# Mixture-of-experts output product over two steps with the weights stationary, and a second layer norm shared among the engines

**Profiler page.** One profiled execution on the slowest core, in us unless ns is written; L12 is line 12 of the kernel. 1 busy time (PEld: TensorE's weight loads), 2 busy tenths in 40 slices (PEclk: granted clock), 3 DMA queues, 4 the chain that ended last, 5 costly groups with the idle time before them and its releaser, 6 DMA issues.

```text
span 502.8 us, 24264 instructions
## 1 busy us (share of the span) xinstructions
PE 367.6 (73%) x10097; PEld 273.0 (54%) x10097; DVE 423.3 (84%) x2699; ACT 244.5 (49%) x413; POOL 187.5 (37%) x335
## 2 busy tenths in 40 slices
PE   5979856736567787786987796789788786945564
PEld 3445543313445566574757564666577466845464
DVE  2458985997999899999999999997999999798405
ACT  2897574765354425652654454435454652223104
POOL 1023350442244461538072626351744446423210
PEclk9979955978567678876878697668777967755759
DMA  8800000000000000000000000000000000000001
GB/s 247 175 1 1 2 0 0 1 3 0 3 4 3 4 5 3 3 5 25 3 3 26 5 2 5 24 5 2 6 25 5 2 4 27 3 5 5 25 4 43
DMA packets 7662, 8.96 MB, mean 18 GB/s; under 512 B 896, under 2 KB 6912, under 8 KB 7424
## 3 DMA queue, kind: packets, MB, share of 16 engines
q1 hardware_dynamic: 6976, 7.34, 5.3%
q10 hardware_dynamic: 576, 0.07, 0.1%
HBM read 5.31 MB, written 2.10 MB: 15 GB/s over the span
## 4 chain that ended last, share of the span: by engine, by line
PE 54%; issue 16%; DVE 12%; ACT 5%; ACTq 0%; DVEq 0%
PE psum L966 17%; PE psum L992 17%; PE psum L976 10%; PE psum L943 8%; DVE idx L671 3%; DVE vals L662 1%; ACT L469 1%; DVE picked L711 1%; PE psum L951 1%; PE psum L935 1%; ACT arena L469 1%; DVE arena L742 1%; DVE top L678 1%; DVE arena L746 1%; ACT sims L416 0%
## 5 line engine op out<-in xcount | busy, mean ns | idle before, releaser
L966 PE MATMUL psum<-arena 64*64 64x16 f16 x8192 | 98.2, 184 | 79.0 <-issue 70.6
L966 PEld LDWEIGHTS psum<-arena 64*64 64x64 f16 x8192 | 92.0, 125 | 104.4 <-issue 94.4
L307 POOL TENSOR_TENSOR arena<-arena 128x512 f32<-128x512 f32 x60 | 78.5, 1331 | 48.6 <-DVE arena L746 30.1
L992 PE MATMUL psum<-ko,arena 64*128 64x128 f32 x1024 | 88.8, 349 | 4.0 <-issue 2.8
L461 ACT ACTIVATE arena<-psum 128x1024 f32<-128x1024 f32 x32 | 32.7, 1022 | 115.1 <-PE psum L966 115.1
L992 PEld LDWEIGHTS psum<-ko,arena 64*128 64x128 f32 x1024 | 85.9, 261 | 4.9 <-issue 4.6
L671 DVE FIND_INDEX8 idx<-vals,sims 128x8 uint32<-128x32 f32 x512 | 82.7, 184 | 0.0
L976 PE MATMUL psum<-x1T,trn 128*64 128x256 f32 x512 | 65.6, 413 | 19.3 <-ACT arena L469 19.3
L742 DVE TENSOR_TENSOR arena<-iota,listsT 128x4096 f16<-128x4096 f16 x32 | 74.7, 2333 | 3.4 <-PE psum L966 3.4
L976 PEld LDWEIGHTS psum<-x1T,trn 128*64 128x64 f32 x512 | 35.4, 146 | 48.4 <-ACT arena L469 30.8
L286 POOL TENSOR_SCALAR zscaled<-zinv 128x16 f32<-128x16 f32 x14 | 3.6, 254 | 145.9 <-DVE arena L746 144.1
(11 more groups left out here) (125 smaller groups left out, 511.3 us busy)
## 6 DMA issues: line engine op xcount, KB each, us to landing
x<-in_L_attn_x_dram SPq DMA_DIRECT2D x8, 256.0 KB, 4.5
out_dram<-nat SPq DMA_DIRECT2D x7, 256.0 KB, 2.5
ko<-in_L_ffn_key_out_dram SPq DMA_DIRECT2D x2, 512.0 KB, 9.1
nat<-in_L_ffn_key_in_dram SPq DMA_DIRECT2D x2, 256.0 KB, 9.1
nat<-in_L_ffn_keys_dram SPq DMA_DIRECT2D x2, 128.0 KB, 4.9
out_dram<-nat SPq DMA_DIRECT2D x2, 128.0 KB, 1.7
nat<-in_L_attn_W_delta_dram SPq DMA_DIRECT2D x1, 64.0 KB, 3.2
nat<-in_L_attn_W_in_dram SPq DMA_DIRECT2D x1, 64.0 KB, 3.1
```

Source lines behind the costliest of these rows:

```text
L307: pool.tensor_tensor(values[:, js], p[:, js], values[:, js], ALU.mult).then_inc(s["a_done"], 1)
L966: end = pe.matmul(psum[64 * e:64 * e + 64, at:at + NJ], hotx[rows, g, :, e], hotw[rows, part, g, :, e], start=(part == 0), stop=(part == 1))
L992: end = pe.matmul(y_base(m)[:, e, m % 2], gl[rows, m % GL, j, :], ko[rows, j, :], start=(j == 0), stop=(j == NJ - 1))
```

**Starting point.**

| What | Value |
|---|---|
| time, median of 3 runs | 508.08 us (505.86 to 510.47) |
| profiled execution, its own time | 504.58 us |
| its span | 502.8 us |
| mean granted TensorE clock | 0.759 |
| TensorE matmuls (PE) busy | 367.6 us, 73% |
| VectorE (DVE) busy | 423.3 us, 84% |
| ScalarE (ACT) busy | 244.5 us, 49% |
| GpSimd (POOL) busy | 187.5 us, 37% |
| chain of waits that ended last | PE 54%, issue 16%, DVE 12%, ACT 5% |

**Task.**

```python
def _L0_ffn_ref(inputs, gamma, beta, w_q, keys, key_in, key_out):
    x = inputs.reshape(b * n, d)
    xn = (x - mean(x, 0)) * rsqrt(var(x, 0) + BN_EPS) * gamma + beta
    q = (xn @ w_q.T).reshape(b, n, 2, h, kd).transpose(2, 0, 1, 3, 4)
    sim = einsum('pbnhd,hkpd->pbnhk', q, keys)
    s, i = top_k(sim, 8)
    all_scores = (sx[..., :, None] + sy[..., None, :]).reshape(b, n, h, 64)
    all_idx = (ix[..., :, None] * nk + iy[..., None, :]).reshape(b, n, h, 64)
    scores, pk = top_k(all_scores, 8)
    idx = take_along_axis(all_idx, pk, -1)
    o = einsum('bnd,bnhkd->bnhk', inputs, key_in[idx])
    o = gelu(o, approximate=False) * softmax(scores, -1)
    return einsum('bnhk,bnhkd->bnd', o, key_out[idx])

x = layernorm(x + attn(x))
x = layernorm(x + ffn(x))
```

**Patch.** The output product is computed once for two steps: key_out is the stationary operand, the weighted values of both steps move past it (256 columns), and the result is transposed. ScalarE copies it out of PSUM, and TensorE turns it back. For the first five quads TensorE adds the residual in the same accumulation, by a matmul of the identity with x1, and ScalarE takes the statistics of the second layer norm: a copy with a running sum, then squares with a running sum. The last three quads keep residual and statistics on VectorE. The input products and their GELU move to the even steps, the output products are done in the odd ones. At the end, quad 6 goes through the new product, its turn back stands behind the last scatter, and the last two steps keep the old product. The order of the last evacuations, norms and weighings changes with it. New semaphores and buffers are left out of the diff.

```diff
@@ -43,7 +43,7 @@
     SW = 2 * P
     NI, NJ = 64, 16
     GL = 6
-    GELU_STEP = (0,) + tuple(range(1, NS - 2, 2))
+    GELU_STEP = tuple(range(0, NS, 2))
     JR = NJ // 2
     assert D == P and KD == P and NK == 32 and H == 8 and NE == NI * NJ
 
@@ -164,7 +171,7 @@
             xn_done sim_mm sims_ready vals_done idx_done ixf_done cand_done top_done dif_done ex_done
             lo_done code_done dt_done sgn_done hi_done hi_copied picked_done exk_done codes_done z_done zinv_done zs_done
             wk_done whi_done wlo_done conv_done lists_mm lists_evac hoty_done hot_done
-            p_mm p_evac g_mm gelu_done a_done a_tail y2_mm zf_done st2_done mv2_done sd2 rstd2_done nmr2_done
+            p_mm p_evac g_mm gelu_done a_done a_tail yt_mm yt_evac y2_mm zf_done st2_done mv2_done sd2 rstd2_done nmr2_done
             out_done stored""".split()
         s = {n: sem(n) for n in names}
 
@@ -172,8 +179,15 @@
 
             return 0 if m * 2 + hf in (2 * NS - 5, 2 * NS - 3, 2 * NS - 1) else b_p
 
+        def y_quad(q):
+
+            return y_other if q == NCH - 2 else y2
+
+        def y_turned(q):
+            return bank(4 if q == NCH - 2 else 6).rearrange("p (n d) -> p n d", n=CH)
+
         def y_base(m):
-            return y_other if m in (NS - 4, NS - 3, NS - 1) else y2
+            return y_last if m == NS - 1 else y2
 
         W_GROUPS = ((0, 4), (4, 5), (5, 9), (9, 13), (13, 17))
 
@@ -321,12 +335,13 @@
                     weigh(NS - 4, 1)
                 candidate_codes(m)
                 over_eighth(m)
-            pool.wait_ge(s["hot_done"], 2 * NS - 3)
+            pool.wait_ge(s["hot_done"], 2 * NS - 4)
             for hf in range(2):
                 weigh(NS - 3, hf)
+            pool.wait_ge(s["hot_done"], 2 * NS - 3)
+            weigh(NS - 2, 0)
             pool.wait_ge(s["hot_done"], 2 * NS)
-            for hf in range(2):
-                weigh(NS - 2, hf)
+            weigh(NS - 2, 1)
 
         @block.scalar
         def _(act):
@@ -461,7 +476,7 @@
                 act.activation(dst, src, ACT.Copy, scale=1.0 / W_SCALE).then_inc(s["p_evac"], 1)
 
             def gelus(q):
-                wait(act, "y2_mm", q * 2 - 4)
+                wait(act, "yt_mm", q - 2)
                 for r in range(JR):
                     if r == 2:
                         signs(GELU_STEP[q])
@@ -470,11 +485,35 @@
                                    b_g[r % 2].rearrange("p (j m w) -> p j m w", j=2, m=2), ACT.Gelu).then_inc(
                                        s["gelu_done"], 1)
 
+            def y_out(q):
+                wait(act, "yt_mm", q + 1)
+                wait(act, "y2_mm", q)
+                act.activation(yT, y_quad(q), ACT.Copy).then_inc(s["yt_evac"], 1)
+
+            def stats2(q):
+                act.wait_ge(s["y2_mm"], q + 1)
+                wait(act, "out_done", q)
+                for t in range(CH):
+                    end = act.activation(zf[:, t, :], y_turned(q)[:, t], ACT.Copy, accum_out=sum2[:, t:t + 1])
+                end.then_inc(s["zf_done"], 1)
+                act.wait_ge(s["zf_done"], q + 1)
+                wait(act, "nmr2_done", q)
+                act.mul(neg2[:, :], sum2[:, :], -1.0 / D).then_inc(s["st2_done"], 1)
+                act.wait_ge(s["st2_done"], q + 1)
+                for t in range(CH):
+                    end = act.activation(dump[:, t, :], zf[:, t, :], ACT.Square, bias=neg2[:, t:t + 1],
+                                         accum_out=sq2[:, t:t + 1])
+                end.then_inc(s["mv2_done"], 1)
+
             def spread2(q):
                 wait(act, "mv2_done", q + 1)
                 wait(act, "nmr2_done", q)
                 wait(act, "out_done", q)
-                act.activation(rstd2[:, :], mv2[:, :, 1], ACT.Sqrt, bias=eps[:, 0:1]).then_inc(s["sd2"], 1)
+                if q < NCH - 3:
+                    act.activation(rstd2[:, :], sq2[:, :], ACT.Sqrt, bias=eps[:, 0:1], scale=1.0 / D).then_inc(
+                        s["sd2"], 1)
+                else:
+                    act.activation(rstd2[:, :], mv2[:, :, 1], ACT.Sqrt, bias=eps[:, 0:1]).then_inc(s["sd2"], 1)
 
             def norm_out(q):
                 wait(act, "nmr2_done", q + 1)
@@ -507,6 +546,8 @@
                 if m >= 2:
                     lists_out(m - 2)
                 exps(m)
+                if m >= 6 and m % 2 == 0:
+                    stats2(m // 2 - 3)
                 if m == NS - 1:
                     p_out(m - 3, 1)
                 if m >= 1:
@@ -520,6 +561,8 @@
                     sims_out(m + 1)
                 if m + 2 < NS:
                     normed(m + 2)
+                if m == NS - 1:
+                    y_out(NCH - 3)
                 if m >= 1:
                     convert(m - 1)
                 if m == NS - 1:
@@ -528,21 +571,25 @@
                     gelus(GELU_STEP.index(m))
                 else:
                     signs(m)
-                if m >= 5 and m % 2:
-                    spread2(m // 2 - 2)
+                if 5 <= m < NS - 1 and m % 2:
+                    y_out(m // 2 - 2)
                 if m >= 6 and m % 2 == 0:
+                    spread2(m // 2 - 3)
+                if m >= 7 and m % 2:
                     norm_out(m // 2 - 3)
             p_out(NS - 3, 0)
+            p_out(NS - 3, 1)
             high_copied(NS - 1)
-            p_out(NS - 3, 1)
+            p_out(NS - 2, 0)
             convert(NS - 1)
             lists_out(NS - 1)
-            p_out(NS - 2, 0)
-            norm_out(NCH - 3)
+            y_out(NCH - 2)
             p_out(NS - 2, 1)
             p_out(NS - 1, 0)
+            spread2(NCH - 3)
+            p_out(NS - 1, 1)
+            norm_out(NCH - 3)
             spread2(NCH - 2)
-            p_out(NS - 1, 1)
             norm_out(NCH - 2)
             for u in range(2):
                 spread2_half(u)
@@ -750,13 +797,8 @@
 
             def residual(q):
                 wait(dve, "out_done", q)
-                wait(dve, "y2_mm", q * 2 + 2)
-                if q == NCH - 3:
-                    dve.wait_ge(s["lists_evac"], NS - 1)
-                dve.tensor_tensor(zf.rearrange("p (m e) d -> p m e d", e=2),
-                                  y_base(2 * q).rearrange("p e m d -> p m e d"),
-                                  x1[:, q * CH:(q + 1) * CH, :].rearrange("p (m e) d -> p m e d", e=2),
-                                  ALU.add).then_inc(s["zf_done"], 1)
+                wait(dve, "y2_mm", q + 1)
+                dve.tensor_tensor(zf, y_turned(q), x1[:, q * CH:(q + 1) * CH, :], ALU.add).then_inc(s["zf_done"], 1)
                 wait(dve, "zf_done", q + 1)
                 for t in range(CH):
                     end = dve.bn_stats(st2[:, t, :], zf[:, t, :])
@@ -772,6 +814,12 @@
                 wait(dve, "rstd2_done", q + 1)
                 dve.scalar_tensor_tensor(out=nmr2[:, :], in0=mv2[:, :, 0], scalar=-1.0, in1=rstd2[:, :],
                                          op0=ALU.mult, op1=ALU.mult).then_inc(s["nmr2_done"], 1)
+
+            def scales_here(q):
+                dve.wait_ge(s["sd2"], q + 1)
+                dve.reciprocal(rstd2[:, :], rstd2[:, :]).then_inc(s["rstd2_done"], 1)
+                dve.wait_ge(s["rstd2_done"], q + 1)
+                dve.tensor_tensor(nmr2[:, :], neg2[:, :], rstd2[:, :], ALU.mult).then_inc(s["nmr2_done"], 1)
 
             def halves_here(m):
                 dve.wait_ge(s["lists_mm"], m)
@@ -799,10 +847,8 @@
                     hots_of(m - 2, 0)
                     if m < NS - 1:
                         sums_of(m - 1)
-                    if m >= 5 and m % 2:
-                        residual(m // 2 - 2)
-                    if m >= 6 and m % 2 == 0:
-                        scales(m // 2 - 3)
+                    if m >= 7 and m % 2:
+                        scales_here(m // 2 - 3)
                     hots_of(m - 2, 1)
             hots_of(NS - 2, 0)
             pack(NS - 1)
@@ -810,14 +856,13 @@
             weights_and_codes(NS - 1)
             halves_here(NS - 1)
             hots_of(NS - 2, 1)
-            scales(NCH - 3)
             for hf in range(2):
                 hots_of(NS - 1, hf)
...
                 n = slice(2 * u, 2 * u + 2)
                 dve.wait_ge(s["out_done"], NCH - 1)
-                dve.wait_ge(s["y2_mm"], NS - 1 + u)
+                dve.wait_ge(s["y2_mm"], NCH + u)
                 dve.tensor_tensor(zf[:, n, :], y_base(NS - 2 + u)[:, :, u], x1[:, T - 4 + 2 * u:T - 2 + 2 * u, :],
                                   ALU.add).then_inc(s["zf_done"], 1)
                 dve.wait_ge(s["zf_done"], NCH + u)
@@ -837,16 +882,18 @@
                 dve.scalar_tensor_tensor(out=nmr2[:, n], in0=mv2[:, n, 0], scalar=-1.0, in1=rstd2[:, n],
                                          op0=ALU.mult, op1=ALU.mult).then_inc(s["nmr2_done"], 1)
 
-            residual(NCH - 2)
+            residual(NCH - 3)
             dve.wait_ge(s["gelu_done"], NCH * JR)
             for hf in range(2):
                 if hf == 1:
```

(66 more changed lines are left out.)

**Predicted.** It took VectorE (29.1 of 30 us) and TensorE (24.3 us of matmuls) as full in the steady stretch. 508 - 5 (five pairs) - 4 (end) = 499 us; it predicted 499.5, between 490 and 509.

**Effect.** Slower: a run takes 3.0% more time than it did.

The changed kernel takes 521.79 us (median of 10 runs, 517.84 to 525.09), the kernel before 506.89 us beside it: a ratio of 1.0304, with a 95% interval of 1.0258 to 1.0349. It is 14.9 us slower. The profiled execution spans 518.6 us, 15.8 more than before.

What follows compares the result with a forecast made beforehand.

Steps and rivals of the forecast that it cites:

- a gain of about 1 us a pair of steps: Steady stretch: lighter VectorE and evenly spread input and output products save about 1 us a pair, 5 us over five pairs.
- 4 us of gain in the end: End: 2.0 us of residual before the next one-hots go, and 2 us are saved behind the last scatter.
- TensorE's work for two steps to be about 0.6 us less: TensorE, two steps: about 4.1 us saved on the output product, 3.5 us added by the turn back.
- The output product was taken at 7.4 us: TensorE, two steps: output product falls from 11.6 to 7.4 us, priced from the input product of equal matmul number and width.
- The turn back was taken at 3.5 us: TensorE, two steps: 16 added matmuls of 128 columns at 0.22 us each, together 3.5 us.
- VectorE's 2 us a pair: VectorE, two steps: sum, statistics and aggregation go, 2.0 us, and with them its waiting for the product.
- the even spread of input and output products: Odd and even steps: spreading these products evenly, together with the lighter VectorE, gains about 1 us a pair.
- Behind the last scatter: End: leftover product and residual no longer stand before the closing products; 2 us saved.
- The way to the other side: ScalarE's new work delays the copy for VectorE's pick and next scores: 2 us longer a pair, about 515 us; slower by over 1%: 0.15.
- that work at 4.5 us a pair: ScalarE, half idle, takes over some 4.5 us of copies and squares, ahead of the copy VectorE's second pick waits for.

**Why the prediction was wrong.**

The forecast was 499.5 us (its terms add up to 499), a gain; measured were 521.8 us, a loss of 14.9 against 506.9.

Two parts of the change cost time, and each costs it by itself. By the medians the main one is the move of the experts' input products and their GELU from the odd to the even steps: made alone in the kernel before, it cost 12.0 us. The other is the new output product: without the move it cost 8.0 us. Four kernels that ran beside each other show it (medians, us; the new product stands there with ScalarE's statistics behind the GELU):

| | input products at the old steps | at the even steps |
|---|---|---|
| old output product | 507.16 (kernel before) | 519.16 |
| new output product | 515.14 | 524.47 |

The move costs 12.0 us with the old product and 9.3 with the new one. The new output product, with its turn back and all else that the change brings, costs 8.0 and 5.3 us. Which of the two costs more isn't clear of the noise: alone they gave ratios of 1.0252 (1.0195 to 1.0309) and 1.0178 (1.0134 to 1.0221). The changed kernel has both, and its 521.8 us are within a few us of the lower right corner: the place of the statistics, the only difference, moved nothing that the intervals separate (ratios of 1.0304 and 1.0352). The parts hang together, though: in the changed kernel, with its statistics ahead of ScalarE's copy, putting only the input products back made it slower, 538.9 us. The move is a cost in the other arrangements; with that place of the statistics the old steps are worse still.

So the forecast failed at two steps: it took the new order of input and output products as a gain of about 1 us a pair of steps, where each pair got 2.4 us longer, and it counted 4 us of gain in the end, which got 11.9 us longer. Point by point (four pairs are steps 6 to 13):

- *The prediction held TensorE's work for two steps to be about 0.6 us less.* That net was nearly right, with both terms off. The output product was taken at 7.4 us from the input product of the same width and count, and took 9.4 (37.5 us in four pairs); its granted clock was 0.75 to 0.77, where the input product that gave the price ran at 1.00. The turn back was taken at 3.5 us and took 1.9 to 2.6 us. Over four pairs 46.9 us became 37.5 plus 8.2: TensorE gets hardly lighter.
- *It counted VectorE's 2 us a pair, and its waiting for the product, as worth part of a microsecond.* The work and that wait did go (180.9 to 174.7 us of work in four pairs, 5.4 us of waiting), but 22.1 us of waiting for a copy by ScalarE came, and VectorE's idle time rose from 9.9 to 25.8 us. A kernel with the new output product and the old VectorE work wasn't clearly slower (516.2 us, beside 515.1 without that work; ratios of 1.0283 and 1.0178 with intervals that overlap). Here relief of VectorE was worth nothing that can be measured.
- *It took the even spread of input and output products over the steps as a gain, together 1 us a pair.* This step failed. Each pair got 2.4 us longer. TensorE's work isn't better spread: the even step of the changed kernel takes 28 us and the odd one 20 to 24, where the kernel before has 18 to 20 and 27 to 31. And the move, together with the output product's going to the odd steps, took away what had covered ScalarE. Before, 5 to 6 us of output product stood on TensorE between the scatter and the input product, while ScalarE evacuated that scatter and did its small jobs; the wait left over was 1.2 us. In the changed even step the input product follows the scatter directly, and TensorE waits 2.4 to 4.6 us. The 256 matmuls take 41.4 instead of 29.8 us. Of these 11.6 us, 8.3 fall behind the waits, where the granted clock is 0.50 for a time; 3.3 fall ahead of them, in two of the four steps, whose first 16 matmuls run at about 0.5 behind a pause of the scatter. With the longer waits it is 20.4 us in four pairs, of which faster scores and scatter give a part back.
- *That wait is a symptom as well as a cost.* With the input product moved behind the second scatter (and the statistics behind the GELU) the wait for GELU fell from 12.9 to 2.0 us, and the kernel took 532.1 us: the scatter waited 25.7 us for ScalarE and VectorE in its stead. And in the kernel before with only the steps changed the wait for GELU didn't grow; there VectorE's residual waited 17.2 us for the output product instead of 5.4, and through its one-hots and GpSimd that held up TensorE's lists by 13.2 us. The even placement lost each time, at another wait.
- *It counted 4 us of gain in the end.* This step failed too. The end, from the lists of step 14 on, grew by 11.9 us. The residual did go out of the chain, but with the move each input product but the first comes a step later, and the last one stands in the end with 11.1 us of matmuls and 2.5 us of wait. The prediction read the new order of steps as a matter of spread and not of shift. In single profiled runs the move lengthened the end by 7.6 us with the old product and by 12.6 with the new one. The start, which holds one input product less, gained only 5.7 us. Moving only the last one a step forward didn't help (525.2 us): the step that then held it grew from 22.4 to 31.3 us. Behind the last scatter 0.8 us were gained (15.8 instead of 16.6 us), not 2; there the last norms now wait for each other's stores, 4.2 and 2.7 us in the chain.
- *The way to the other side that it named*, 515 us, was ScalarE's new work ahead of the copy for VectorE's second pick. It took that work at 4.5 us a pair, from no row; in the trace it is 3.1 us of statistics and 0.6 us of copy. The waits are there (22.1 us in the four pairs), but what they are worth in this kernel isn't settled. With the statistics moved behind the GELU it took 524.5 us, yet VectorE still waited 21.4 us for that copy, mostly in the other steps. With the input products in the old steps the same place of the statistics costs 23.8 us (538.9 against 515.1), and taking the statistics off ScalarE altogether gained nothing there (516.2). At the even steps no kernel with the new product and without ScalarE's statistics was run.

What stays open: why the new output product costs 5 to 8 us although TensorE's work is about equal. With the input products at the old steps and the statistics behind the GELU, the kernel of 515.1 us, the cost stands in the four pairs (199.0 us against 190.8) and not in the end (100.7 against 100.9). Its trace shows steps of 17 to 19 and of 31 to 33 us in turn, with the output product for two steps and the input product in the same step, VectorE waiting 21.1 us for ScalarE's copy, and scatter that waits 5.1 us for ScalarE and VectorE; that the unequal steps are the cause is argued and wasn't tried.

**What to carry to other kernels.**

Where several engines work in order and are nearly full, as here, don't take moving a block by a step as neutral: ask what its place had covered on the other engines, and whether the shift carries it out of a start with slack into an end without. When a wait in the trace looks like the cause, take it away and see whether the time falls; here one such wait went and another took its place. Test the parts of a change in a square, each with and without the other, before giving the loss to one of them: here one part taken back by itself made the kernel slower.

**What the runs showed of the hardware.**

A wait of 4 us on TensorE cost twice: first the wait, then 5.5 us at a granted clock of 0.50, in which 28 matmuls of the input product ran that at 1.00 would take 3.2 us (an estimate: 48 took 5.51 us there); a wait of 1.1 us left the clock at 1.00. Shorter pauses went either way: behind a scatter's pause of 2.0 us the input product began at 1.00 in one step and at 0.50 in another. An activation with a running sum is followed by a second record, the read of the accumulator (208 and 187 ns, medians), but the two overlap, and one tile of 128 columns costs ScalarE about 0.25 us as a copy and 0.39 us as a square, from start to start. The switch to the table of GELU takes 1.28 us and the activation follows 0.01 us later.
